# Second attention of 32 heads: layer norm statistics by two summing passes of ScalarE, VectorE's sums a step later and its output additions last

## The chip, the cores and the metric

One core of a Trainium2 chip runs the whole program in one launch. The core has TensorE (PE: matrix products and transposes into PSUM), VectorE (DVE), ScalarE (ACT), GpSimd (POOL, which doesn't read PSUM) and SyncE (SP, which issues the DMAs). Each engine works through its own list of instructions in order, and they wait for each other by semaphores. The metric is the device time of one execution in microseconds (us).

## The reference, cut to what matters

The program is eight gated residual blocks on `x` (32 x 64 x 512, float32): cross attention or feed forward, each as `x = x + tanh(gate) * block(layernorm(x))`, with `(x - mean) / sqrt(var + 1e-5)` as layer norm. The change lies in block 5, an attention of 32 query heads over 8 key/value heads with 16 columns each, and in the statistics that block 6 needs:

```
Q = layernorm(x) @ Wq + bq;  K = ctx @ Wk + bk;  V = ctx @ Wv + bv
scores = einsum('bhgqd,bhkd->bhgqk', Q, K) * 16 ** -0.5
y = einsum('bhgqk,bhkd->bhgqd', softmax(scores), V)
x = x + tanh(g_xattn[2]) * (y @ Wo + bo)
# block 6: a layer norm ahead of a layer norm with gain and bias, then two products
#          of operands rounded to 8 bits by row
h = layernorm2(layernorm(x), gamma, beta)
```

Two layer norms in a row need only the row's mean and variance of `x` once: block 6 uses mean and (var (1 + eps) + eps²)^-1/2.

## The kernel before

`x` stays in SBUF as 16 tiles `env.x[:, t, :]` of 128 rows x 512 (two batches of 64 rows each). The stage `attention2_phase` handles tiles in groups of ST = 4 and batches b = 0..31 one after the other, one per step s of a loop that every engine runs in its own words. Lists fix what is done in which step: `turns` (tile t is transposed), `project` (values, keys, or one of four query products of a group of 4 tiles), `out_tile` (the out projection of tile t is in step 2t + 4). Turned tiles are in the odd steps 3 to 17, and before them in the first steps; products of projections are in steps 0, 2 to 7, 10 to 15 and 18 to 22.

Step s on each engine:

- TensorE: turns the probabilities of b = s-2 (`turn_probs`, L1859) once GpSimd has scaled them; turns a tile (L1796); a projection (L1807 queries, L1816 keys, L1826 values); scores of b = s+1 (L1848), which go into the one PSUM buffer that `shift(s)` must have read; mixes b = s-2 with the values (L1872) into the `heads` bank; in even steps from 4 the out projection (L1884, L1888). `mix` of an even batch waits for `y_ready`, VectorE's last read of `heads`.
- VectorE: `shift(s)`: maxima (L2030) and subtraction (L2034); low parts of a turned tile (L2014); values out (L2024); `add_out`, the output tile added into `x` (L2054), in odd steps; `heads_low` in even ones (L2046); `normalized`, the tile that will be turned next (L2007); `total(s)`: sum of the exponentials (L2038) and reciprocal (L2042); then `moments` of a tile that is turned two steps later (L1993 to L2000) and `quant.moments` of the tile just added out (L1576 to L1581), both by `bn_stats` and `bn_aggr`.
- ScalarE: evicts the turned probabilities of b = s-2 (L1946), exponential of b = s (L1942), evictions of a turned tile (L1922), keys (L1931) or queries (L1937), in odd steps the high part of the heads (L1950), in steps 22 to 29 rounds a block of the next stage's weights (L1605).
- GpSimd: `block_keys(s+3)` (L1741), `normalize(s)` (the product of exponentials and reciprocals, L1756), `block_values` (L1749), low parts of weights (L1728, L1732), `norm` (variance to the power -1/2, L1723) and `quant.factors` (L1586), the same for block 6.

Ahead of the loop the first four tiles are normalized and turned while ScalarE and GpSimd split the weights into a high and a low bfloat16 part; the first projections wait for all of the low parts (`w_ready`). PSUM holds three banks (`ring`) that turns, projections and out projections use in turn; each is written again only when it has been evicted.

Of the kernel before, what the change touches and what calls it, by code (L numbers as in the profile page):

```python
# [15 lines left out]
ALU = mybir.AluOpType  # L16
# [1531 lines left out]
class QuantStart:  # L1548
# [3 lines left out]
    def __init__(self, nc, ctx, env, d):  # L1552
# [9 lines left out]
        self.stats = sb("stats", [P, 6])  # L1562
        self.mv = sb("mv", [P, NT, 2])
        self.ve = sb("ve", [P, NT])
        self.rr = sb("rr", [P, NT])
        self.in_, self.id_set, self.maxima, self.w_scaled, self.stats_done, self.mv_done, self.ve_ready = map(sem, (
            "in", "id", "maxima", "w_scaled", "stats", "mv", "ve"))
# [4 lines left out]
    def moments(self, dve, t, pace):  # L1572
        nc = self.nc
        if t:
            dve.wait_ge(self.mv_done, t)
        nc.vector.bn_stats(self.stats[:], self.env.x[:, t, :]).then_inc(self.stats_done, 1)  # L1576
        dve.wait_ge(self.stats_done, t + 1)
        nc.vector.memset(pace[:], 0.0)
        nc.vector.bn_aggr(self.mv[:, t, :], self.stats[:]).then_inc(self.mv_done, 1)
        dve.wait_ge(self.mv_done, t + 1)  # L1580
        nc.vector.tensor_scalar(self.ve[:, t:t + 1], self.mv[:, t, 1:2], 1.0 + EPS, EPS * EPS, ALU.mult, ALU.add)\  # L1581
            .then_inc(self.ve_ready, 1)
# [25 lines left out]
def attention2_phase(nc, env, d, quant):  # L1608

    scale = float(HD2) ** -0.5  # L1610
    with ExitStack() as ctx:
# [17 lines left out]
        pace = sb("pace", [P, 1])  # L1629
        stats = sb("stats", [P, 2, 6])  # L1630
        mv = sb("mv", [P, 2, 2])
# [22 lines left out]
        ln_link, var_ready, rstd_ready, tile_ready = map(sem, ("ln_link", "var", "rstd", "tile"))  # L1654
# [59 lines left out]
        def _(pool):  # L1714
# [203 lines left out]
        def _(act):  # L1918
            def turned(t):
# [45 lines left out]
            for s in range(STEPS2):  # L1965
# [14 lines left out]
                if s % 2 and 3 <= s < B + 3:  # L1980
                    heads_out((s - 3) // 2)
                if 22 <= s < 22 + 2 * KC:
                    quant.round_weights(act, s - 22)

        @block.vector
        def _(dve):
# [3 lines left out]
            def moments(t):  # L1990
                if t >= 2:
                    dve.wait_ge(tile_ready, t - 1)
                nc.vector.bn_stats(stats[:, t % 2, :], env.x[:, t, :]).then_inc(ln_link, 1)  # L1993
                dve.wait_ge(ln_link, 2 * t + 1)
                nc.vector.memset(pace[:], 0.0)
                nc.vector.bn_aggr(mv[:, t % 2, :], stats[:, t % 2, :]).then_inc(ln_link, 1)
                dve.wait_ge(ln_link, 2 * t + 2)
                if t >= 2:
                    dve.wait_ge(rstd_ready, t - 1)
# [1495 lines left out]
```

## Time and profile before

| | us |
|---|---|
| median of 3 runs | 2641.6 (2641.15 to 2644.24) |
| the profiled execution | 2642.5, span 2640.7 |
| busy in the span: PE / DVE / ACT / POOL | 2313.2 / 1856.0 / 1300.5 / 1093.2 |
| in 1382 to 1620 us: PE / DVE / ACT / POOL | 194.50 / 181.39 / 93.36 / 99.84 of 238 |
| granted TensorE clock, mean of the span / of 1382 to 1620 us | 0.957 / 0.91 |

The span is the time between the first and the last instruction of the profiled execution. All later times are microseconds from its start; the stage starts at 1347.9. A row of a timeline gives start, length, engine, line, operation, what it writes and reads, and in brackets the idle time of the engine just before it and what ended it. Matmul rows may cover several instructions (x8), and a few of them can be missing.

### The profile page before, as it was taken

Reading aid. Unit: us, or ns where it says so; the run is one execution under the profiler, and the core shown is the slowest. Engines: PE = TensorE matmul, PEld = TensorE weight load, DVE = VectorE, ACT = ScalarE, POOL = GpSimd, SP = SyncE. Lnnn points to the kernel's source line nnn. Section 1 sums busy time; section 2 is a strip of 40 time slices with the busy share of each in tenths; the row PEclk is TensorE's granted clock in tenths of the full one; section 3 lists DMA queues with packets and bytes.
Section 4 is the critical chain, followed back from the end, with each engine's and each line's share of the span. In section 5 each row is a group of like instructions: output and inputs, shape, how many; then the busy total and the mean of one; then the engine's idle time right before and its main releaser. Section 6 shows DMA issues by size and latency. Waiting matters only on the chain. (4 is left out here: it accounts for less than half of the span.)

```text
span 2640.7 us, 42869 instructions
## 1 busy us (share of the span) xinstructions
PE 2313.2 (88%) x16316; PEld 1263.7 (48%) x16496; DVE 1856.0 (70%) x3032; ACT 1300.5 (49%) x2526; POOL 1093.2 (41%) x900
## 2 busy tenths in 40 slices
PE   2899999999999999688878886758889887899998
PEld 1565555555555655345444443324444444334444
DVE  6576767767677766567657875828888884887765
ACT  3344444444444444345433343646767764456665
POOL 2233332323332321123335432555565554466665
PEclk9999999999999999799888998879999998899999
DMA  4110101010101000200010001010000000210000
GB/s 167 41 41 1 41 2 41 1 41 2 41 1 41 1 33 1 67 17 25 9 62 9 5 1 30 1 39 25 17 17 25 17 13 1 85 61 17 17 17 17
DMA packets 25713, 72.01 MB, mean 27 GB/s; under 512 B 3170, under 2 KB 12002, under 8 KB 23324
## 3 DMA queue, kind: packets, MB, share of 16 engines
q1 hardware_dynamic: 25500, 69.14, 7.4%
q8 instruction: 137, 2.24, 0.4%
q14 instruction: 76, 0.62, 0.1%
HBM read 63.89 MB, written 4.19 MB: 26 GB/s over the span
## 5 line engine op out<-in xcount | busy, mean ns | idle before, releaser
L524 PE MATMUL a_ring<-a_w,a_ot 128*128 128x512 bf16 x1504 | 336.9, 381 | 2.0 <-issue 0.3
L450 PE MATMUL a_ring<-x_high,a_w 128*128 128x512 bf16 x961 | 296.8, 380 | 1.6
L3134 PE MATMUL f_ring<-f_xt,f_wgu 128*128 128x512 bf16 x877 | 229.3, 381 | 3.3 <-ACT f_part L3207 0.7
L3297 DVE SCALAR_TENSOR_TENSOR f_part<-f_ring,f_s_cols,f_part 128x512 f32<-128x512 f32 x224 | 167.9, 749 | 89.8 <-ACT f_part L3207 86.7
L524 PEld LDWEIGHTS a_ring<-a_w,a_ot 128*128 128x128 bf16 x1536 | 146.0, 98 | 174.8 <-issue 9.5
L392 POOL TENSOR_TENSOR a_q_r<-a_q_se,a_minus_half 128x16 f32<-128x16 f32 x32 | 92.8, 2900 | 328.6 <-DVE a_q_se L706 328.6
L3207 ACT ACTIVATE f_part<-f_ring,f_s_cols 128x512 f32<-128x512 f32 x224 | 153.2, 685 | 118.1 <-PE f_ring L3134 118.0
L3071 POOL TENSOR_TENSOR f_part<-f_part 128x512 f32<-128x512 f32 x112 | 159.4, 1424 | 118.3 <-DVE f_part L3297 118.3
L450 PE MATMUL a_ring<-x_low,a_w 128*128 128x512 bf16 x512 | 194.3, 380 | 1.8 <-issue 0.2
L434 PE MATMUL a_ring<-a_w,ctx_high 128*128 128x256 bf16 x1024 | 171.9, 275 | 25.0 <-DVE a_w L743 21.8
L581 ACT ACTIVATE a_sc<-a_sc 128x1024 f32<-128x1024 f32 x32 | 33.8, 1057 | 314.5 <-DVE a_sc L651 314.5
L3147 PE MATMUL f_out<-f_wd,f_h 128*128 128x512 bf16 x657 | 178.3, 379 | 4.4 <-POOL f_h L3076 3.2
L383 POOL TENSOR_TENSOR a_sc<-a_sc,a_rden 128x1024 f32<-128x1024 f32 x32 | 60.8, 1901 | 275.2 <-DVE a_rden L658 275.2
L2579 POOL TENSOR_TENSOR a_qe<-a_qe,a_rqsum 128x1024 f32<-128x1024 f32 x64 | 121.7, 1901 | 126.6 <-DVE a_rqsum L2886 126.6
L450 PEld LDWEIGHTS a_ring<-x_high,a_w 128*128 128x128 bf16 x1024 | 100.3, 98 | 120.4 <-issue 7.4
L669 DVE TENSOR_TENSOR a_q<-a_ring,a_q 128x512 bf16<-128x512 f32 x128 | 88.3, 690 | 86.0 <-ACT a_q L575 85.8
L434 PE MATMUL a_ring<-a_w,ctx_low 128*128 128x256 bf16 x512 | 140.5, 274 | 0.0
L574 ACT ACTIVATE a_q_sq<-a_ring 128x512 f32<-128x512 f32 x128 | 76.4, 597 | 124.6 <-PE a_ring L450 124.6
L3134 PEld LDWEIGHTS f_ring<-f_xt,f_wgu 128*128 128x128 bf16 x896 | 85.6, 98 | 108.3 <-issue 4.7
L2865 DVE TENSOR_REDUCE a_nmax<-a_k 128x2 f32<-128x1024 f32 x64 | 78.3, 1223 | 71.2 <-PE a_k L2626 71.1
L434 PEld LDWEIGHTS a_ring<-a_w,ctx_high 128*128 128x128 bf16 x1024 | 98.3, 99 | 51.5 <-issue 22.6
L1756 POOL TENSOR_TENSOR a_sc<-a_sc,a_rden 128x1024 f32<-128x1024 f32 x32 | 60.8, 1901 | 142.1 <-DVE a_rden L2042 142.1
(378 smaller groups left out, 5507.0 us busy)
## 6 DMA issues: line engine op xcount, KB each, us to landing
staged<-in_w SPq DMA_DIRECT2D x8, 2560.0 KB, 23.1
staged<-in_f_w SPq DMA_DIRECT2D x14, 768.0 KB, 4.2
x_res<-in_x SPq DMA_DIRECT2D x4, 1024.0 KB, 10.1
ctx_f<-in_ctxT SPq DMA_DIRECT2D x4, 1024.0 KB, 14.7
e_c_f<-in_ctx SPq DMA_DIRECT2D x8, 512.0 KB, 3.5
last_rows_f<-in_ctx SPq DMA_DIRECT2D x16, 256.0 KB, 3.0
last_ct<-in_ctxT SPq DMA_DIRECT2D x16, 256.0 KB, 2.8
out_x<-x_res SPq DMA_DIRECT2D x16, 256.0 KB, 2.0
```

Of the source, the lines that this page charges most:

```text
L392: nc.gpsimd.tensor_tensor(q_r[:], q_se[:], minus_half[:], ALU.pow).then_inc(rq_ready, 1)
L434: last = nc.tensor.matmul(out[:, j * KVCOLS:(j + 1) * KVCOLS], env.ct[a][:, c, t * P:(t + 1) * P], wg[b][:, WKV0 + c * KVCOLS:WKV0 + (c + ...
L450: last = nc.tensor.matmul(out[:], wg[a][:, cols:cols + HD0], env.xt[b][:, c, (k % NS) * W:(k % NS + 1) * W], start=(c == 0 and i == 0), st ...
L524: last = nc.tensor.matmul(out[:], ot[a][:, h, t * P:(t + 1) * P], wg[b][:, WO0 + h * D:WO0 + (h + 1) * D], start=(h == 0 and i == 0), stop ...
L669: nc.vector.tensor_tensor(q[1][:, :, h, :], bank(n, k, QI + h)[:].rearrange("p (b s) -> p b s", s=S), q[0][:, :, h, :], ALU.subtract)\
L2579: nc.gpsimd.tensor_tensor(e, e, rqsum[:, n].unsqueeze(3).broadcast_to([P, 2, H3, HD3]), ALU.mult)\
L2865: nc.vector.tensor_reduce(nmax[:, t % 2, :, m], k_ps[:], AX.X, ALU.max, negate=True)\
L3071: nc.gpsimd.tensor_tensor(part[:, s % 2, i, 0, :], part[:, s % 2, i, 0, :], part[:, s % 2, i, 1, :], ALU.add).then_inc(summed, 1)
L3134: last = nc.tensor.matmul(bank(key)[:], wgu[:, c, i, k * P:(k + 1) * P], xt[p][:, n % 2, k, :], start=(p == 0), stop=(p == 1))
L3147: last = nc.tensor.matmul(out_ps[t][:], h[a][:, s % 3, t * P:(t + 1) * P], wd[b][:, c, :], start=(c == 0 and p == 0), stop=(c == C3 - 1 an ...
L3207: nc.scalar.activation(part[:, s % 2, i, k // 2, :], bank(key)[:], ACT.Copy, scale=s_cols[:, c, i, k:k + 1]).then_inc(act_out, 1)
L3297: nc.vector.scalar_tensor_tensor(acc, bank(key)[:], s_cols[:, s % C3, i, k:k + 1], acc, ALU.mult, ALU.add).then_inc(dve_out, 1)
```

## The change

Three edits, in `QuantStart`, in `attention2_phase` and in one use in the next stage.

1. The statistics of a tile are no longer computed on VectorE by `bn_stats`/`bn_aggr` (4 instructions) but on ScalarE by 3: a copy scaled by -1/512 that accumulates the row to minus the mean, a square with that as bias that accumulates the centred squares, and a 1-column copy to variance plus eps. The two large outputs go to an unused bfloat16 `scratch`. Users add `minus_mean` where they subtracted the mean. This holds for the 16 tiles normalized in this stage (`moments`) and the 16 output tiles (`quant.moments`). An output tile's statistics are now queued on ScalarE in the step after its addition, at the end of that step's list.
2. On VectorE `total` of batch s-1 stands right behind `shift(s)` instead of `total(s)` near the end of step s; `add_out` moves from before `heads_low` to the end of the step.
3. GpSimd's `norm` moves ahead of `normalize(s)` in its step and waits also for `tile_ready`; `quant.factors` comes two tiles later.

```diff
-    def moments(self, dve, t, pace):          # QuantStart
-        nc.vector.bn_stats(self.stats[:], self.env.x[:, t, :]).then_inc(self.stats_done, 1)
...
+    def moments(self, act, t, scratch):
+        nc, tile = self.nc, self.env.x[:, t, :]
+        nc.scalar.activation(scratch[:, 0, :], tile, ACT.Copy, scale=-1.0 / D, accum_out=self.minus_mean[:, t:t + 1])\
+            .then_inc(self.mean_done, 1)
+        act.wait_ge(self.mean_done, t + 1)
+        nc.scalar.activation(scratch[:, 1, :], tile, ACT.Square, bias=self.minus_mean[:, t:t + 1],
+                             accum_out=self.squares[:, t:t + 1]).then_inc(self.squares_done, 1)
+        act.wait_ge(self.squares_done, t + 1)
+        nc.scalar.activation(self.ve[:, t:t + 1], self.squares[:, t:t + 1], ACT.Copy, scale=(1.0 + EPS) / D,
+                             bias=EPS * EPS).then_inc(self.ve_ready, 1)
@@ gpsimd
             def norm(t):
                 pool.wait_ge(var_ready, t + 1)
+                if t >= 2:
+                    pool.wait_ge(tile_ready, t - 1)
...
                 if s + 3 < B:
                     block_keys(s + 3)
+                for t in turns.get(s + 2, ()):
+                    norm(t)
                 normalize(s)
...
-                for t in turns.get(s + 2, ()):
-                    norm(t)
-                if s >= 8 and s % 4 == 0:
-                    quant.factors(pool, s // 2 - 3)
-            for t in range(B // 2 - 3, NT, 2):
+                if s >= 12 and s % 4 == 0:
+                    quant.factors(pool, s // 2 - 5)
+            for t in range(B // 2 - 5, NT, 2):
                 quant.factors(pool, t)
@@ scalar (its moments(t) is like the one above, with two columns used in turn)
+            moments(0)
+            moments(1)
             act.wait_ge(env.staged.loaded["a2"], 16)
             for c in range(KC):
                 nc.scalar.activation(w[0][:, c, :], w_f[:, c, :], ACT.Copy).then_inc(w_high, 1)
+            moments(2)
+            moments(3)
             for t in turns[-2]:
                 turned(t)
...
                 queries_out(("q", 0, j))
+                if j < len(turns[-1]):
+                    moments(turns[-1][j])
             for t in turns[-1]:
                 turned(t)
+            for t in turns[0] + turns[1]:
+                moments(t)
             for s in range(STEPS2):
...
                     heads_out((s - 3) // 2)
+                for t in turns.get(s + 2, ()):
+                    moments(t)
+                if s - 2 in out_tile:
+                    act.wait_ge(dve_out, count["out", out_tile[s - 2]])
+                    quant.moments(act, out_tile[s - 2], scratch)
                 if 22 <= s < 22 + 2 * KC:
                     quant.round_weights(act, s - 22)
+            act.wait_ge(dve_out, count["out", NT - 1])
+            quant.moments(act, NT - 1, scratch)
@@ vector (all moments of the stage are gone here)
             def total(b):
+                if b:
+                    dve.wait_ge(rden_ready, b)
                 dve.wait_ge(ex_done, b + 1)
...
                 if s < B:
                     shift(s)
+                if 1 <= s <= B:
+                    total(s - 1)
                 for t in turns.get(s - 1, ()):
                     turned_low(t)
                 if project.get(s - 1, "-")[0] == "v":
                     values_out(project[s - 1])
-                if s - 1 in out_tile:
-                    add_out(out_tile[s - 1])
                 if s % 2 == 0 and 4 <= s < B + 4:
                     heads_low((s - 4) // 2)
                 for t in turns.get(s + 1, ()):
                     normalized(t)
-                if s < B:
-                    total(s)
-                for t in turns.get(s + 2, ()):
-                    moments(t)
                 if s - 1 in out_tile:
-                    dve.wait_ge(dve_out, count["out", out_tile[s - 1]])
-                    quant.moments(dve, out_tile[s - 1], pace)
+                    add_out(out_tile[s - 1])
```

VectorE in an odd step late in the loop and the start of the next, before: maxima and shift, addition of the output tile, sum and reciprocal, four instructions of statistics, then the even step's maxima.

```order
L2030 TENSOR_REDUCE a_mx<-a_s 128x16
L2034 TENSOR_TENSOR a_sc<-a_s,a_mx 128x1024
L2054 SCALAR_TENSOR_TENSOR x_res<-a_ring,tanh_gates,x_res 128x512
L2038 TENSOR_REDUCE a_den<-a_sc 128x16
L2042 RECIPROCAL a_rden<-a_den 128x16
L1576 BN_STATS quant_stats<-x_res 128x6
L1578 MEMSET a_pace 128x1
L1579 BN_AGGR quant_mv<-quant_stats 128x2
L1581 TENSOR_SCALAR quant_ve<-quant_mv 128x1
L2030 TENSOR_REDUCE a_mx<-a_s 128x16
L2034 TENSOR_TENSOR a_sc<-a_s,a_mx 128x1024
L2046 TENSOR_TENSOR a_y<-a_heads,a_y 128x2x4x64
```

The same two steps after (L2048 and L2052 are maxima and shift, L2058 and L2062 sum and reciprocal, L2074 the addition, L2066 the low part of the heads):

```order
L2048 TENSOR_REDUCE a_mx<-a_s 128x16
L2052 TENSOR_TENSOR a_sc<-a_s,a_mx 128x1024
L2058 TENSOR_REDUCE a_den<-a_sc 128x16
L2062 RECIPROCAL a_rden<-a_den 128x16
L2074 SCALAR_TENSOR_TENSOR x_res<-a_ring,tanh_gates,x_res 128x512
L2048 TENSOR_REDUCE a_mx<-a_s 128x16
L2052 TENSOR_TENSOR a_sc<-a_s,a_mx 128x1024
L2058 TENSOR_REDUCE a_den<-a_sc 128x16
L2062 RECIPROCAL a_rden<-a_den 128x16
L2066 TENSOR_TENSOR a_y<-a_heads,a_y 128x2x4x64
```

The statistics are gone, the sum is that of the batch before and stands behind the shift, and the addition is last in its step.

ScalarE at the start of the stage, before: the weights' high parts, then evictions of turned tiles, keys and queries.

```order
L1956 ACTIVATE a_w<-staged 128x768 x4
L1922 ACTIVATE a_xt<-a_ring 128x4x128 x4
L1931 ACTIVATE a_kt<-a_ring,a_qk_bias 128x512
L1937 ACTIVATE a_q<-a_ring,a_qk_bias 128x8x64 x4
L1922 ACTIVATE a_xt<-a_ring 128x4x128
L1942 ACTIVATE a_sc<-a_sc 128x1024
L1972 ACTIVATE a_wo<-a_wo_f 128x512 x2
```

After, from the second tile's statistics on (the first tile's three instructions stand ahead of them; L1974 is the weights' split, L1938 the eviction of turned tiles):

```order
L1924 ACTIVATE a_scratch,a_minus_mean<-x_res 128x512
L1927 ACTIVATE a_scratch,a_squares<-x_res,a_minus_mean 128x512
L1932 ACTIVATE a_var_eps<-a_squares 128x1
L1974 ACTIVATE a_w<-staged 128x768 x4
L1924 ACTIVATE a_scratch,a_minus_mean<-x_res 128x512
L1927 ACTIVATE a_scratch,a_squares<-x_res,a_minus_mean 128x512
L1932 ACTIVATE a_var_eps<-a_squares 128x1
L1924 ACTIVATE a_scratch,a_minus_mean<-x_res 128x512
L1927 ACTIVATE a_scratch,a_squares<-x_res,a_minus_mean 128x512
L1932 ACTIVATE a_var_eps<-a_squares 128x1
L1938 ACTIVATE a_xt<-a_ring 128x4x128 x4
L1947 ACTIVATE a_kt<-a_ring,a_qk_bias 128x512
```

Two tiles' statistics now stand ahead of the split and two between the split and the first evictions.

GpSimd in the first steps of the loop, before (L1741 block of keys, L1756 product of probabilities, L1749 block of values, L1723 norm):

```order
L1741 TENSOR_TENSOR a_k_block<-a_kt,a_g_mask 128x256
L1756 TENSOR_TENSOR a_sc<-a_sc,a_rden 128x1024
L1749 TENSOR_TENSOR a_v_block<-a_v,a_v_mask 128x2x4x128
L1723 TENSOR_TENSOR a_rstd<-a_var_eps,a_minus_half 128x1
L1741 TENSOR_TENSOR a_k_block<-a_kt,a_g_mask 128x256
L1756 TENSOR_TENSOR a_sc<-a_sc,a_rden 128x1024
L1732 TENSOR_TENSOR a_wo<-a_wo_f,a_wo 128x512 x2
```

After (L1743, L1758, L1751 and L1725 are the same four):

```order
L1743 TENSOR_TENSOR a_k_block<-a_kt,a_g_mask 128x256
L1725 TENSOR_TENSOR a_rstd<-a_var_eps,a_minus_half 128x1
L1758 TENSOR_TENSOR a_sc<-a_sc,a_rden 128x1024
L1751 TENSOR_TENSOR a_v_block<-a_v,a_v_mask 128x2x4x128
L1743 TENSOR_TENSOR a_k_block<-a_kt,a_g_mask 128x256
L1725 TENSOR_TENSOR a_rstd<-a_var_eps,a_minus_half 128x1
L1758 TENSOR_TENSOR a_sc<-a_sc,a_rden 128x1024
```

The norm stands ahead of the product in its step, no longer behind it; the block of values still stands behind the product.

## Rows read from the trace of the kernel before

**Rows 1.** By stretch of the stage: length, busy us of each engine, granted clock

```profile
1460.00:1500.00 40.00, 38.88 (x284) 22.07 (x283) 33.58 (x61) 16.34 (x22) 19.00 (x17) 0.97 0.00 1
...
1444.00:1449.00 5.00, 4.67 (x18) 1.48 (x12) 3.81 (x5) 0.00 (x0) 3.14 (x3) 0.55 0.23 52
```

**Rows 2.** Waits in 1382 to 1620 us: who waited for whom, us in total, times, longest

```profile
PE a_s L1848 <- DVE a_sc L2034: 31.8, 11, 4.3
```

**Rows 3.** Timeline of two steps: start, length, engine, line, operation, idle before

```profile
1549.64 2.76 PE L1888 MATMUL a_ring<-a_wo,a_y 128*128 128x512 bf16 x12
...
1552.24 1.04 PE L1859 MATMUL a_t<-ident,a_sc 128*128 128x128 f32 x8
...
1553.31 1.02 ACT L1946 ACTIVATE a_pt<-a_t 128x1024 f32<-128x1024 f32 x1 [4.22 <-PE a_t L1859]
...
1554.23 1.05 ACT L1942 ACTIVATE a_sc<-a_sc 128x1024 f32<-128x1024 f32 x1
...
1555.32 1.22 DVE L2038 TENSOR_REDUCE a_den<-a_sc 128x16 f32<-128x1024 f32 x1 [2.12 <-ACT a_sc L1942]
...
1556.74 0.64 DVE L1576 BATCH_NORM_STATS2 quant_stats<-x_res 128x6 f32<-128x512 f32 x1
...
1558.95 1.23 DVE L2034 TENSOR_TENSOR a_sc<-a_s,a_mx 128x1024 f32<-128x1024 f32 x1
...
1560.32 1.35 PE L1848 MATMUL a_s<-a_k_block,a_q 64*128 64x256 f32 x8 [4.27 <-DVE a_sc L2034]
...
1561.60 1.08 PE L1872 MATMUL a_heads<-a_pt,a_v_block 128*32 128x256 f32 x8
```

**Rows 4.** Timeline of VectorE, shifts of batches 4, 20, 22 and 30

```profile
1410.94 1.23 DVE L2034 TENSOR_TENSOR a_sc<-a_s,a_mx 128x1024 f32<-128x1024 f32 x1
...
1532.83 1.22 DVE L2034 TENSOR_TENSOR a_sc<-a_s,a_mx 128x1024 f32<-128x1024 f32 x1
...
1545.60 1.23 DVE L2034 TENSOR_TENSOR a_sc<-a_s,a_mx 128x1024 f32<-128x1024 f32 x1
...
1601.36 1.23 DVE L2034 TENSOR_TENSOR a_sc<-a_s,a_mx 128x1024 f32<-128x1024 f32 x1
```

**Rows 5.** Groups by line in 1340 to 1625 us: busy, mean ns, idle before

```profile
L2046 DVE TENSOR_TENSOR a_y<-a_heads,a_y 128x512 bf16<-128x512 f32 x16 | 10.9, 683 | 1.5 <-ACT a_y L1950 1.4
...
L1756 POOL TENSOR_TENSOR a_sc<-a_sc,a_rden 128x1024 f32<-128x1024 f32 x32 | 60.8, 1901 | 142.1 <-DVE a_rden L2042 142.1
...
L1749 POOL TENSOR_TENSOR a_v_block<-a_v,a_v_mask 128x1024 f32<-128x1024 f32 x4 | 9.5, 2363 | 0.0
```

**Rows 6.** Timeline of TensorE at full clock: projections, scores, mixing

```profile
1368.76 10.52 PE L1807 MATMUL a_ring<-a_xt,a_w 128*128 128x512 bf16 x47
...
1450.84 1.13 PE L1848 MATMUL a_s<-a_k_block,a_q 64*128 64x256 f32 x8
...
1451.91 0.64 PE L1872 MATMUL a_heads<-a_pt,a_v_block 128*32 128x256 f32 x8
```

**Rows 7.** Groups by line of ScalarE, whole program

```profile
L1972 ACT ACTIVATE a_wo<-a_wo_f 128x512 bf16<-128x512 f32 x4 | 2.3, 613 | 0.0
...
L2370 ACT ACT_TABLE_LOAD x1 | 1.3, 1283 | 0.0
```

**Rows 8.** Timeline of ScalarE in the next attention: reading the accumulator

```profile
1759.41 0.19 ACT L2776 ACTIVATION_READ_ACCUMULATOR a_kexp<-a_k,a_nmax 128x1 f32 x1
```

**Rows 9.** Timeline of the stage's start

```profile
1347.87 3.04 ACT L1956 ACTIVATE a_w<-staged 128x768 bf16<-128x768 f32 x4 [3.27 <-PEq L46]
...
1354.04 6.60 POOL L1728 TENSOR_TENSOR a_w<-staged,a_w 128x768 bf16<-128x768 f32 x4
...
1354.17 1.78 DVE L2007 TENSOR_SCALAR a_tiles<-x_res,a_mv,a_rstd 128x512 f32<-128x512 f32 x1 [0.51 <-POOL a_rstd L1723]
...
1381.24 1.22 DVE L2030 TENSOR_REDUCE a_mx<-a_s 128x16 f32<-128x1024 f32 x1 [6.99 <-PE a_s L1848]
```

**Rows 10.** Timeline of the stage's end: its last instruction

```profile
1628.85 0.70 POOL L1586 TENSOR_TENSOR quant_rr<-quant_ve,quant_minus_half 128x2 f32<-128x2 f32 x1 [11.47 <-DVE quant_ve L1581]
```

More of the change, by code:

```diff
@@ L1561, in __init__ @@
         self.minus_half = sb("minus_half", [P, 2])
-        self.stats = sb("stats", [P, 6])
-        self.mv = sb("mv", [P, NT, 2])
+        self.minus_mean = sb("minus_mean", [P, NT])
+        self.squares = sb("squares", [P, NT])
         self.ve = sb("ve", [P, NT])
         self.rr = sb("rr", [P, NT])
-        self.in_, self.id_set, self.maxima, self.w_scaled, self.stats_done, self.mv_done, self.ve_ready = map(sem, (
-            "in", "id", "maxima", "w_scaled", "stats", "mv", "ve"))
+        self.in_, self.id_set, self.maxima, self.w_scaled, self.mean_done, self.squares_done, self.ve_ready = map(sem, (
+            "in", "id", "maxima", "w_scaled", "mean", "squares", "ve"))
     def load(self, sp):
         sp.dma_start(self.gains, self.d["f2_reps"][:, 0:2, :]).then_inc(self.in_, 16)
-    def moments(self, dve, t, pace):
-        nc = self.nc
-        if t:
-            dve.wait_ge(self.mv_done, t)
-        nc.vector.bn_stats(self.stats[:], self.env.x[:, t, :]).then_inc(self.stats_done, 1)
[L1577 to L1582, printed above, removed]
+    def moments(self, act, t, scratch):
[8 more added lines that the diff above has]
+                             bias=EPS * EPS).then_inc(self.ve_ready, 1)
     def factors(self, pool, t):
@@ L1628, in attention2_phase @@
         minus_half = sb("minus_half", [P, 1])
-        pace = sb("pace", [P, 1])
-        stats = sb("stats", [P, 2, 6])
-        mv = sb("mv", [P, 2, 2])
+        minus_mean = sb("minus_mean", [P, 2])
+        squares = sb("squares", [P, 2])
+        scratch = sb("scratch", [P, 2, D], BF16)
         var_eps = sb("var_eps", [P, 2])
@@ L1653, in attention2_phase @@
         ring_full, act_out, dve_out, turned_high = map(sem, ("ring_full", "act_out", "dve_out", "turned_high"))
-        ln_link, var_ready, rstd_ready, tile_ready = map(sem, ("ln_link", "var", "rstd", "tile"))
+        mean_done, squares_done, var_ready, rstd_ready, tile_ready = map(sem, (
+            "mean", "squares", "var", "rstd", "tile"))
         v_moved, v_block_ready, k_block_ready = map(sem, ("v_moved", "v_block", "k_block"))
@@ L1918, in _, with moments @@
         def _(act):
+            def moments(t):
+                if t >= 2:
+                    act.wait_ge(tile_ready, t - 1)
+                nc.scalar.activation(scratch[:, 0, :], env.x[:, t, :], ACT.Copy, scale=-1.0 / D,
+                                     accum_out=minus_mean[:, t % 2:t % 2 + 1]).then_inc(mean_done, 1)
+                act.wait_ge(mean_done, t + 1)
+                nc.scalar.activation(scratch[:, 1, :], env.x[:, t, :], ACT.Square, bias=minus_mean[:, t % 2:t % 2 + 1],
+                                     accum_out=squares[:, t % 2:t % 2 + 1]).then_inc(squares_done, 1)
+                act.wait_ge(squares_done, t + 1)
+                if t >= 2:
+                    act.wait_ge(rstd_ready, t - 1)
+                nc.scalar.activation(var_eps[:, t % 2:t % 2 + 1], squares[:, t % 2:t % 2 + 1], ACT.Copy, scale=1.0 / D,
+                                     bias=EPS).then_inc(var_ready, 1)
             def turned(t):
@@ L1988, in _ @@
             flat = lambda a: a.rearrange("p h j g s -> p (h j g) s")
[L1990 to L1999, printed above, removed]
-                nc.vector.tensor_scalar(var_eps[:, t % 2:t % 2 + 1], mv[:, t % 2, 1:2], EPS, None, ALU.add)\
-                    .then_inc(var_ready, 1)
             def normalized(t):
@@ L2006, in normalized @@
                 dve.wait_ge(rstd_ready, t + 1)
-                nc.vector.tensor_scalar(tiles[:, t % 2, :], env.x[:, t, :], mv[:, t % 2, 0:1],
-                                        rstd[:, t % 2:t % 2 + 1], ALU.subtract, ALU.mult).then_inc(tile_ready, 1)
+                nc.vector.tensor_scalar(tiles[:, t % 2, :], env.x[:, t, :], minus_mean[:, t % 2:t % 2 + 1],
+                                        rstd[:, t % 2:t % 2 + 1], ALU.add, ALU.mult).then_inc(tile_ready, 1)
             def turned_low(t):
@@ L2055, in add_out @@
                                                ALU.mult, ALU.add).then_inc(dve_out, 1)
-            moments(0)
-            moments(1)
             for t in turns[-2]:
                 normalized(t)
-                if t + 2 < ST:
-                    moments(t + 2)
             for t in turns[-2]:
                 turned_low(t)
-            for t in turns[-1]:
-                moments(t)
             dve.wait_ge(w_in, 16 * LOADS)
@@ L2078, in _ @@
             for t in turns.get(0, ()):
-                moments(t)
                 normalized(t)
-            for t in turns.get(1, ()):
-                moments(t)
             for s in range(STEPS2):
@@ L2207, in quantized_phase @@
         biases = sb("biases", [P, 2, D])
-        gains, w_f, w_s, mv, rr = quant.gains, quant.w_f, quant.w_s, quant.mv, quant.rr
+        gains, w_f, w_s, rr = quant.gains, quant.w_f, quant.w_s, quant.rr
         w_t = sb("w_t", [P, 2, KC, D], BF16)
```

6 lines of the change are left out of this document (3 added, 3 removed).

## The prediction

> **What bounds the kernel now.** The change touches one of six stages, the second attention, so after the page, where TensorE is the busiest engine, I read the view by stretches. The stage runs from 1347.9 us to the last factor's end at 1629.55 us. Where it projects queries in every step TensorE is busy 38.88 of 40 us at a granted clock of 0.97; in a stretch without projections it ran at 0.55, close to the lower level (1.2 GHz of 2.4), where TensorE had just waited for scores and heads [rows 1]. The stage is therefore not one case: part of it is TensorE's own work, part is waiting. The waits name it: scores (L1848) waited 31.8 us for VectorE's shift (L2034) [rows 2].
>
> The timeline of two steps late in the stage shows a closed loop [rows 3]. Out projection (1549.64), transposes (1552.24), ScalarE's eviction (1553.31), behind it in ScalarE's queue the exponential of the odd step (1554.23), only then VectorE's sum (1555.32) with its reciprocal, the statistics of the output tile (1556.74), the even step's maxima and shift (1558.95), and only then scores (1560.32, after 4.27 us of idle), mixing (1561.60) and the next out projection. Added up by the starts: 2.6 + 1.07 + 0.92 + 1.09 + 1.42 + 0.96 (statistics) + 1.25 + 1.37 + 1.28 + 1.0 = 12.96, and 13.35 is what this pair took from shift to shift (1545.60 to 1558.95, [rows 4]). Sum and statistics stand in that loop.
>
> **The sum over the stage** goes by the shift of batch b. Those of b = 4 and b = 30 start at 1410.94 and 1601.36 [rows 4], 13 pairs of steps, 190.4 us, 14.65 a pair.
>
> *1. The sum a step later.* VectorE no longer waits for the exponential: in step s it shifts b = s, then sums b = s-1, whose exponential is long over. The loop through ScalarE opens. Two are left. The first: scores are full (call this 0), maxima and shift of the even step 1.25 + 1.2 = 2.45, sum and reciprocal 1.42, low part of the heads 0.69 [rows 3, 5], giving 4.6; mixing needs that last one (y_ready) and ends at 5.3, the out projection (12 x 0.22 with its bias row, 2.9) at 8.2, transposes 0.95 more, scores 1.13 [rows 6]: 10.3 us a pair. ScalarE's pieces in such a pair are 2 x 1.02 + 2 x 1.05 + 0.6 + one tile of statistics; they lie beside it. The second loop is scores 1.25, shift 2.45, sum 1.42, GpSimd's product 1.9 [rows 5], transposes 1.04: 8.1 for two steps, so the later sum costs nothing until TensorE reaches the transposes in order, where the product has ended by 3.4 after the shift.
>
> *2. Pairs with projections.* TensorE's own work: per pair 5.2 (transposes 1.04, scores 1.13, mixing 0.64, twice, less 0.07 of overlap at each), 2.9 out projection, 2.65 for every projection (10.52 / 4) [rows 6], 0.5 where a tile is turned. Two projections and a turn are 14.0, without a turn 13.5, one projection 10.75. VectorE's part there (2 x 3.9 + 0.75 + 0.69 + 0.68 + 0.54 = 10.5) and ScalarE's (4.1 + 2 x 0.68 + 1.2 + 2 tiles of statistics = 10.4) lie beside it. Two pairs (b = 8 and 16) have a turn, no projection and the values' eviction on VectorE ahead of the heads (two halves, each taken like the 0.68 of L2046): 10.3 + 0.5 + 1.4 + 0.7 = 12.9.
>
> From b = 4 to 30: 5 x 14.0 + 2 x 13.5 + 2 x 12.9 + 10.75 + 3 x 10.3 = 164.5 instead of 190.4: **-26.0**. Most of it comes from the six pairs with one projection or none; where TensorE is packed there is 0.5 to 1 us a pair.
>
> *3. Statistics on ScalarE.* Removed from VectorE: 31 times (0.66 + 0.3), on the path only inside the sum above. Added on ScalarE, per tile: a copy of 128x512 with fixed scale 0.61, of which 0.50 till the next starts, the accumulator's read 0.19, the same with a column as bias, taken 0.08 longer, 0.58 + 0.19, a 128x1 operation taken like that read, about 0.2 [rows 7, 8], and two waits on its own result, about 0.05 each: **1.85 us** for 1.05. Not shown by this trace is a wait of ScalarE on its own accumulator: from 0 to 0.4 each gives 1.75 to 2.6. I take 1.85, next to the rows.
>
> *4. The start* pays for it. Before, ScalarE split the weights at 1347.87 while VectorE took the statistics. Now two tiles go ahead of the split on ScalarE (3.7), the split (3.04), two tiles behind it (3.7); GpSimd has all four norms ahead of its 6.60 us of low weight parts, which began at 1354.04 and now begin at 1347.9 + 3.7 + 3.04 + 3.7 + 0.8 = 1359.1 [rows 9]. Values' projection starts at 1365.8 instead of 1360.7: +5.1. Tile 5 is needed by VectorE ahead of its first maxima; its statistics are queued on ScalarE behind the last query eviction and tile 4's (+1.85 + 0.7 norm + 0.55, against maxima at 1381.24 that waited only for scores): +2.5. Then block_values(0), which ran on GpSimd behind the product of b = 0, now is behind a sum that waits for the second shift. VectorE's values_out stands in its queue before shift 2 and waits for it. In absolute times: maxima 0 start at 1388.9, the shift ends at 1391.35; TensorE's turn of tile 5, values' projection and scores 1 follow, shift 1 ends at 1395.8; sum 1.45, product 1.90, block of values 2.35 [rows 5], values out 1.4, tile 0.5, maxima and shift 2.45: shift 2 ends at 1405.9. From there to the end of shift 4 it is TensorE's work of a pair without out projection (5.2 + 5.3 + 2 turns = 11.5; worked through by queue 11.2), so shift 4 starts at 1415.9 for 1410.94 [rows 4]. At b = 4: **+5.0**.
>
> *5. The end.* From the last even shift (1601.36 + 1.23) the kernel before needs 26.95 us to the last factor, which ends at 1629.55 [rows 10]. After: out projection ends 5.8 after it, transposes and eviction 7.75, exponential 31 8.8, sum 10.3, heads 11.0, mixing 11.7, out 14.6, transposes 15.6, eviction 16.6, mixing 17.3, heads in two parts 18.65, out 21.5, addition 22.3, statistics 24.2, factor 24.95: **-2.0**. Of what is won, the last tile's statistics give back 0.8 (1.85 for 1.05).
>
> *6. At nothing:* the product of an output tile's factors two steps later (last needed in the next stage), `add_out` behind the rest (its ring bank is asked for again some 5 us later), the added waits on tile_ready and rden_ready, long met. If ScalarE were full the first would show in evictions.
>
> Sum: -26.0 + 5.0 - 2.0 = -23.0 on the profiled execution's 2642.5 gives 2619.5; the median of before is 0.9 lower. **Forecast 2620 us.**
>
> **A rule weighed.** VectorE's normalization of a tile took 1.78 us where it started 0.13 us into GpSimd's weight work, next to 0.54 us for the same operation elsewhere in the stage, its median [rows 9]. The Trainium skill, "SBUF — State Buffer", section "SBUF: two separate sides", says the two engines share a pair of ports under a lock that the earlier one holds for its whole instruction. By that rule the trace agrees. It speaks against this order: before, the tile was normalized with GpSimd idle, now some 2.8 us after the shift, inside the product's 1.5 to 3.4. By the row up to 0.6 us on VectorE in eight pairs; in these TensorE is the longer one, so the sum stays, and if all of it showed it would be 8 x 0.6 = 4.8.
>
> **Rivals.**
> A. *ScalarE's queue.* With 2.6 us a tile the start costs 5 x 0.75 more (four tiles and tile 5), the end 0.75: 2624. For it: no row shows that wait. Against: accumulator reads in a chain take 0.1 us net.
> B. *TensorE stays packed better and its clock stays up.* A pair with two projections once took 12.8 (1532.83 to 1545.60, [rows 4]) where I reckon 13.5; 7 pairs x 0.9 less: 2613.
> C. *The late product.* If TensorE reaches the transposes before GpSimd's product in each pair without projections and waits there, and the lower clock comes with the wait (mixing 1.08 for 0.64, [rows 3, 6]), each of these six pairs loses 1.8: +11: 2631.
> D. *Slower than before.* ScalarE pays a table load of 1.28 us, as the next stage does once [rows 7], before the square and again before the exponential or evictions: a tile costs 4.4 us and its queue sets the pace. Start +17.7; pairs with two projections become ScalarE's (6.7 + 8.8 = 15.5), seven times 1.6; two others 1.3; end +0.6: -26 + 11.2 + 2.6 + 0.6 + 17.7 = +6: 2649. It decides from about 4.15 us a tile. Against: the changed kernel's order has no table load in this stage, and the first attention has squares (L574) and exponentials (L581) in turn after the program's one load at L224. (The Trainium skill, "ScalarE: Activation LUTs", section "Table sets: the hidden batching unit", says that functions come in named sets and each change of set is paid; by that rule 62 loads would be added if the two were in different sets, and the trace shows they share one.)
> E. *It doesn't open the loop:* some wait that I overlook still ties the even shift to the exponential, pairs keep their length and only start and end move: 2642.5 + 5 - 2 = 2645. Little for it, since in the changed order the sum stands behind the next shift.
>
> **Chances.** Forecast 0.53, A 0.12, B 0.16, C 0.12, D 0.03, E 0.04. Range 2609 to 2635: it takes in forecast, A, B and C, each with about 4 us of error in a worked term; D, E and the edges are left out. A change of 0.2% (5.3 us) is what a measurement here can tell. Faster (forecast, A, B, C) 0.93, same (E) 0.04, slower (D) 0.03.
>
> **What would show it.** Maxima (was L2030) idle for scores rather than the sum idle for the exponential; pairs near 10.3 late in the stage and near 14 in the middle; TensorE's first values projection near 1365.8; a tile of statistics of 1.85 on ScalarE; values_out waiting some 3.5 us for v_block once; the next stage starting near 1607. Wrong it is if pairs without projections stay over 12, or the start loses over 10 us.

## The result, and the profile after

| | before | after |
|---|---|---|
| median (range) | 2641.91 (2641.15 to 2644.24) | 2625.61 (2623.9 to 2633.08), 4 runs |
| ratio | | 0.994 [0.9927, 0.9952] |
| stage, from its first instruction to the next stage's first load | 282.6 | 266.0 |

Faster by 16 us; 2620 was forecast, with 2609 to 2635 as the range. The profiled execution happens to be the longest of the four, 2633.1 us. Its stage starts at 1352.5 instead of 1347.9, and outside the stage, in code that the change leaves alone, it is some 7 us longer than the kernel before. So stages are compared below by their length, and places in them by the time since the stage's start; a second profile of the same kernel (c0 below) has a stage of 265.5 with the same pairs within 0.15 us. "A pair" is the time from one even shift to the next.

| | predicted | after | before |
|---|---|---|---|
| shift 4, since the stage's start | 68.0 | 73.7 | 63.1 |
| from shift 4 to shift 30 | 164.5 | 165.5 | 190.4 |
| from shift 30 to the next stage | 27.1 | 26.8 | 29.1 |
| pairs late in the stage | 10.3 | 10.1 | 14.1 |

The waits of the kernel after, 1370 to 1620 us (waited in all, times, longest):

```profile
POOL a_sc L1758 <- DVE a_rden L2062: 82.7, 32, 5.4
ACT a_pt L1962 <- PE a_t L1861: 56.0, 20, 6.3
DVE a_mx L2048 <- PE a_s L1850: 36.1, 17, 5.7
```

TensorE's wait for the shift, 31.8 us before [rows 2], is no longer among the largest (8.1 in the groups by line below), and VectorE now waits where it was to wait, at the maxima (L2048) for scores. The sum's wait for the exponential falls from 31.2 us to 2.2. Groups by line, 1352 to 1620 us:

```profile
L2058 DVE TENSOR_REDUCE a_den<-a_sc 128x16 f32<-128x1024 f32 x32 | 38.7, 1209 | 2.2 <-ACT a_sc L1958 2.2
L1850 PE MATMUL a_s<-a_k_block,a_q 64*128 64x256 f32 x256 | 36.3, 401 | 8.5 <-DVE a_sc L2052 8.1 <-ACT a_q L1953 0.3
...
L2025 DVE TENSOR_SCALAR a_tiles<-x_res,a_minus_mean,a_rstd 128x512 f32<-128x512 f32 x16 | 14.7, 920 | 29.9 <-POOL a_rstd L1725 29.9
```

The timeline of VectorE and TensorE in a pair late in the stage (rows of other engines left out), which answers to [rows 3]:

```profile
1590.52 1.23 DVE L2048 TENSOR_REDUCE a_mx<-a_s 128x16 f32<-128x1024 f32 x1 [1.20 <-PE a_s L1850]
...
1591.78 1.23 DVE L2052 TENSOR_TENSOR a_sc<-a_s,a_mx 128x1024 f32<-128x1024 f32 x1
...
1592.92 1.21 DVE L2058 TENSOR_REDUCE a_den<-a_sc 128x16 f32<-128x1024 f32 x1
...
1593.15 1.14 PE L1850 MATMUL a_s<-a_k_block,a_q 64*128 64x256 f32 x8 [0.97 <-DVE a_sc L2052]
...
1594.34 0.63 DVE L2066 TENSOR_TENSOR a_y<-a_heads,a_y 128x512 bf16<-128x512 f32 x1
...
1595.02 0.64 PE L1874 MATMUL a_heads<-a_pt,a_v_block 128*32 128x256 f32 x8 [0.73 <-DVE a_y L2066]
...
1596.13 2.54 PE L1890 MATMUL a_ring<-a_wo,a_y 128*128 128x512 bf16 x11 [0.16 <-issue]
...
1598.51 1.04 PE L1861 MATMUL a_t<-ident,a_sc 128*128 128x128 f32 x8
```

The sum (L2058) starts as the shift ends, with no idle time ahead of it. The low part of the heads (L2066) stands behind it, and mixing waits for that. This is the first of the two loops in the prediction's item 1, and the bound of these pairs.

One tile's statistics on ScalarE at the stage's start, and the next tile's first pass:

```profile
1352.53 0.63 ACT L1924 ACTIVATE a_scratch<-x_res 128x512 bf16<-128x512 f32 x1 [3.27 <-PEq L46]
1353.07 0.19 ACT L1924 ACTIVATION_READ_ACCUMULATOR a_scratch<-x_res 128x1 f32 x1
1353.28 0.72 ACT L1927 ACTIVATE a_scratch<-x_res,a_minus_mean 128x512 bf16<-128x512 f32 x1
1353.91 0.19 ACT L1927 ACTIVATION_READ_ACCUMULATOR a_scratch<-x_res,a_minus_mean 128x1 f32 x1
1354.13 0.20 ACT L1932 ACTIVATE a_var_eps<-a_squares 128x1 f32<-128x1 f32 x1
1354.24 0.61 ACT L1924 ACTIVATE a_scratch<-x_res 128x512 bf16<-128x512 f32 x1
```

1.71 us a tile, and no table load: between squares and evictions none stands in the stage.

### The profile page after: what moved, and what is told of

Read it like the earlier page. It is cut to its first block and busy times, and to the rows that moved or that the text cites. A ratio compares the mean times of both kernels' runs of the same rounds, so it can differ in the third digit from the quotient of the medians.

```text
span 2631.3 us, 42929 instructions
## 1 busy us (share of the span) xinstructions
PE 2310.9 (88%) x16316; PEld 1263.2 (48%) x16496; DVE 1831.8 (70%) x2904; ACT 1351.3 (51%) x2686; POOL 1094.8 (42%) x900
## 5 line engine op out<-in xcount | busy, mean ns | idle before, releaser
L383 POOL TENSOR_TENSOR a_sc<-a_sc,a_rden 128x1024 f32<-128x1024 f32 x32 | 60.9, 1902 | 275.3 <-DVE a_rden L658 275.3
L2788 ACT ACTIVATE a_qe<-a_qe 128x1024 f32<-128x1024 f32 x64 | 67.7, 1057 | 95.3 <-DVE a_qe L2882 95.3
## 6 DMA issues: line engine op xcount, KB each, us to landing
x_res<-in_x SPq DMA_DIRECT2D x4, 1024.0 KB, 10.2
```

## The experiments

Stage lengths and pairs come from one profile each, and medians stand before them. What the two say of a gain differs by up to some 4 us: the stage starts between 1346.2 and 1352.5 us in these profiles, behind code that is the same in all of them (1346.5 and 1352.5 for one and the same kernel). Comparisons of less than 5 us therefore rest on the stage and its pairs. From one profile of a kernel to the next the pairs repeat within 0.15 us and the stage within 0.5 (266.0 and 265.5 for the changed kernel, 249.9 twice for that of e8 and e10). The kernel before ran beside each set: 2642.2 for c0 to e3, 2643.6 for e4 to e6 and e8, 2642.5 for the others.

**c0: the changed kernel once more**

> The changed kernel once more, to have its time against the kernel before in more rounds and the length of the stage in a second trace. Stage length here and below is from the first ScalarE instruction of the second attention to the first instruction of the stage behind it: 282.6 us before, 266.1 after. If the 7 us that the first trace of the changed kernel shows outside the stage are scatter of that execution, the stage is again 266.1 (within 0.5) and the median is 2642 - 16.5 = 2625.5. If they belong to the change, they are there again.

2624.1 us, ratio 0.9938 [0.9924, 0.9952]; stage 265.5. The median falls by 18.2, the stage by 17.1: the stage holds the gain, and the 7 us outside it in the first profile are not there again.

**e1: only the sum a step later**, in the kernel before (GpSimd's norm ahead of its product, without which the order would lock)

```
 def total(b):
+    if b:
+        dve.wait_ge(rden_ready, b)
...
                     shift(s)
+                if 1 <= s <= B:
+                    total(s - 1)
...
-                if s < B:
-                    total(s)
```

> The kernel before with the sum alone a step later (and GpSimd's norm ahead of its product, which that order needs); all statistics stay on VectorE. Theory: the opened loop is the gain and the statistics on ScalarE only cost at the start. Pairs of steps from b = 4 to 30 as in the changed kernel, 165.5 us (VectorE's odd steps are up to 1.9 longer, but beside TensorE); no later first projection; block_values still behind the later sum, so about +4.3 at b = 4; end 3.1 shorter. Stage 282.6 - 24.9 + 4.3 - 3.1 = 259, some 7 us under the changed kernel, about 2618. Rival: the freed time of VectorE is what shortened the pairs; then pairs without projections keep 1 to 2 us more and the stage is 266 or longer.

2622.4, ratio 0.9929 [0.9916, 0.9943]; stage 258.5, shift 4 at 63.5, from there to shift 30 167.4. In the stage one moved pair of instructions brings 24 us, 7 more than the whole change; the medians show 1.7 of these 7, with ranges that overlap. The stage is the 259 that was expected, but its parts are not: shift 4 comes 0.4 us later than before instead of 4.3, the pairs from there to shift 30 take 1.9 more than expected, and the end is 1.4 shorter than before instead of 3.1.

**e2: only the statistics on ScalarE**, sum and additions in their old places

> The changed kernel with the sum and the output additions back in their old places on VectorE; statistics on ScalarE. Theory: the loop through ScalarE's exponential stays, less 0.96 a pair; start and end pay as in the changed kernel (+8.8 at b = 2, 0.8 at the end). Stage about 282.6 - 9 + 8.8 + 0.8 = 283, so no gain at all. Rival (relief of VectorE is the gain): well under 275.

2634.8, ratio 0.9977 [0.9966, 0.9987]; stage 273.4. Shift 4 comes at 70.1 instead of 63.1, from there to shift 30 174.4 instead of 190.4. The expected 283 missed. While the loop of [rows 3] is closed, the statistics are a member of it (0.96 us in the prediction's own sum), and without them late pairs go from 14.1 to 13.2; but that is only 3.0 of the 16.0 us. Some 11 lie in the pairs of b = 8 and 16 and the two behind them: 17.3, 15.2, 17.0 and 14.8 us before, 13.1, 12.5, 15.3 and 12.4 here. There TensorE's waits for the shift are shorter (2.30, 2.39, 2.89 and 1.95 us before; 1.08, 0.41, 1.08 and 1.00 here), and mixing is at full clock in the first of these pairs; the expectation had no term for them. The wait for the exponential stays, 1370 to 1620 us in the waits of e2:

```profile
DVE a_den L2058 <- ACT a_sc L1958: 29.9, 21, 2.2
```

Between shifts 4 and 30 the later sum alone is worth 23.0, the statistics alone 16.0, both 24.9. They take away the same waiting; the parts of this change do not add up.

**e3: the changed kernel with the first seven tiles' statistics on VectorE**

> The changed kernel with the statistics of the first seven tiles, those ahead of the loop, on VectorE by bn_stats and bn_aggr (one more small operation a tile for minus the mean); all others stay on ScalarE. Theory: the first projection starts where it did before (4.3 us earlier) and the first shift 6 us earlier, everything behind is the same: stage 260. Rival: what is won at the start is lost again at tile 7's statistics and the block of values, stage 264 to 266.

2622.0, ratio 0.9924 [0.9909, 0.9939]; stage 259.2, shift 0 at 33.3 instead of 40.7. No run of it lay above the lowest of c0 (2623.35 against 2623.49). Shift 4 comes at 63.8, 9.4 us earlier than in c0 and 0.7 later than in the kernel before, so the start's price is the statistics queued ahead of weights and evictions on ScalarE. Of the 9.4 us the pair of b = 16 (15.7 instead of 14.2) and the end (28.3 instead of 26.8) take back 3.1.

**e4: turned_low ahead of the sum**

```
+                for t in turns.get(s - 1, ()):
+                    turned_low(t)
                 if 1 <= s <= B:
                     total(s - 1)
-                for t in turns.get(s - 1, ()):
-                    turned_low(t)
```

> The changed kernel with one exchange: turned_low stands ahead of total in VectorE's list. Theory (the pair from shift 2 to shift 4 is long because the queries' product of step 3 waits for turned_low of tile 7, which stands behind the sum; that wait was 2.61 us, the sum with its reciprocal 1.47): the wait falls to about 1.2, the pair from 16.4 to about 14.9, and the stage from 265.5 to about 264. If the lower clock goes with the shorter wait, up to 1.7 us more. Rival (the pair is TensorE's own work at the lower clock whatever it waits for): the pair stays within 0.4 us of 16.4.

2628.3 in 2 runs; stage 265.9. The pair 2 to 4 does what the theory says, clock included: 13.1 instead of 16.3, the wait 0.93 us and the product at full clock. The pair 0 to 2 takes 0.6 more, so shift 4 comes 2.6 us earlier. TensorE's timeline of e4:

```profile
1413.06 2.75 PE L1809 MATMUL a_ring<-a_xt,a_w 128*128 128x512 bf16 x11 [0.93 <-DVE a_xt L2032]
```

The same product in the changed kernel:

```profile
1419.47 4.39 PE L1809 MATMUL a_ring<-a_xt,a_w 128*128 128x512 bf16 x11 [2.61 <-DVE a_xt L2032]
```

The stage is no shorter all the same, where 264 was expected. The pair of b = 16 takes 15.5 instead of 14.2 and the end 28.4 instead of 26.8. TensorE in the pair of b = 16, c0:

```profile
1508.40 1.08 PE L1874 MATMUL a_heads<-a_pt,a_v_block 128*32 128x256 f32 x8 [2.75 <-DVE a_y L2066]
1509.41 0.60 PE L1886 MATMUL a_ring<-a_bo,a_ones 3*128 3x512 bf16 x1
1510.34 3.29 PE L1890 MATMUL a_ring<-a_wo,a_y 128*128 128x512 bf16 x11 [0.33 <-issue]
1513.47 1.04 PE L1861 MATMUL a_t<-ident,a_sc 128*128 128x128 f32 x8
```

and the same stretch of e4:

```profile
1506.78 1.08 PE L1874 MATMUL a_heads<-a_pt,a_v_block 128*32 128x256 f32 x8 [2.75 <-DVE a_y L2066]
1507.79 0.60 PE L1886 MATMUL a_ring<-a_bo,a_ones 3*128 3x512 bf16 x1
1508.72 4.65 PE L1890 MATMUL a_ring<-a_wo,a_y 128*128 128x512 bf16 x11 [0.33 <-issue]
1513.21 1.04 PE L1861 MATMUL a_t<-ident,a_sc 128*128 128x128 f32 x8
```

The instructions, the wait (2.75) and the lower clock in mixing (1.08 for 0.64) are equal. Counted from each stage's start (1346.50 in c0, 1347.56 in e4), e4 gets here 2.7 us earlier, its out projection is slow for longer, and it leaves 1.3 earlier. The last out projection takes the rest: 2.76 us in c0, 4.45 in e4, after the same wait of 1.13. A lead of under 3 us that TensorE brings to places where it waits can be taken back there by the clock.

**e5: heads_low right behind the shift**

> The changed kernel with heads_low right behind the shift, ahead of total, turned_low and values_out. Theory (in pairs without projections the loop is TensorE's: scores, shift 2.45, sum 1.42, low part 0.69, mixing, out projection, transposes, and the sum is in it only by its place): these pairs go from 10.13 us to about 8.9 and the pairs of b = 8 and b = 16 from 14.2 to between 12.0 and 12.8; the stage from 265.5 to about 258. Rival (the later sum delays GpSimd's product, and the transposes wait for it as long as mixing waited before): pairs stay above 9.8 and the stage above 263.

2622.2, ratio 0.9924 [0.9905, 0.9942]; stage 262.1, where 258 was expected. Late pairs 9.33 instead of 10.13 (8.9 expected), the pair of b = 8 11.7 instead of 14.3, that of b = 16 12.9 instead of 14.2; the pairs behind them take back 1.2 and 0.6, and the end 1.1 (its last out projection took 4.45 us instead of 2.76). That the sum's place ahead of the heads bounds those pairs is confirmed; what ends them now is the last eviction of probabilities, in TensorE's timeline of e5:

```profile
1592.15 0.64 PE L1874 MATMUL a_heads<-a_pt,a_v_block 128*32 128x256 f32 x8 [1.11 <-ACT a_pt L1962]
...
1595.46 0.64 PE L1874 MATMUL a_heads<-a_pt,a_v_block 128*32 128x256 f32 x8 [1.20 <-ACT a_pt L1962]
```

**e6: the sum of b = 0 in step 0**

> The changed kernel, but the sum of b = 0 stays in step 0 as in the kernel before. Theory (block_values(0) on GpSimd stands behind the product of b = 0, and VectorE's values_out in step 2 waited 3.85 us for it): that wait goes, the pair from shift 0 to shift 2 shortens from 16.4 to about 13.5, and the stage from 265.5 to about 262.5. Rival (TensorE's projections of the first steps set this pair): the wait goes and the stage stays within 0.7 us of 265.5.

2627.8 in 2 runs; stage 266.6. The pair 0 to 2 takes 13.7 instead of 16.2, as expected; the next takes 17.4 instead of 16.3, the pair of b = 8 15.4 instead of 14.3, the end 28.1. Neither theory nor rival: the wait was on the path, and what it gave was taken back later, as in e4. The queries' product of step 3 waits 2.86 us and takes 5.2 until scores start, 4.3 in c0; the out projection of the pair of b = 8 takes 4.54 instead of 4.22 and the last one 4.08 instead of 2.76.

**e7: 1.1 us more on ScalarE for each of 24 tiles**

> The changed kernel with two further copies of 128x512 on ScalarE ahead of the statistics of tiles 7 to 15 and of the output tiles but the last; their outputs are not used. That is 24 tiles at 1.71 + 1.1 = 2.8 us, the price at which a rival of the prediction saw ScalarE's queue in the way. Theory (behind the first tiles ScalarE's statistics lie beside other work): the stage grows by under 3 us from 265.5, and pairs without projections stay at 10.13. Rival (ScalarE's queue delays evictions and exponentials): 24 x 1.1, up to 26 us more.

2628.3 in 2 runs; stage 266.1, 0.6 more than c0, for 48 added copies that are busy for 30.0 us; late pairs 10.13. From tile 7 on ScalarE has room for 2.8 us a tile. The first tiles and the last, where rival A had its price, were left as they were.

**e8: e3, e4, e5 and e6 together**

> The changed kernel with four edits: the statistics of the first seven tiles on VectorE as before the change, heads_low right behind the shift, turned_low ahead of total, and the sum of b = 0 in step 0. Theory (each takes away a cost of its own: 6.3 us of start, about 7 of sums in TensorE's loop, 1.5 and 3 in the first pairs): the stage falls from 265.5 to about 249, the median to about 2608. Rival (the edits take away the same waits, above all at the start): the stage stays above 255.

2612.0, ratio 0.9881 [0.9864, 0.9897]; stage 249.9, 15.6 shorter than c0. The pair 0 to 2 takes 13.7, 2 to 4 14.2, late pairs 9.33. Tried alone, e3 was worth 6.3 us of stage, e5 3.4, e4 -0.4 and e6 -1.1, which is 8.2 in all; together they bring 15.6, so some of them are worth more beside the others. Which ones was not tried. From shift 4 on no out projection is slow (rows of 2.54 or 2.76 us for all 16), and the granted clock is 1.00 from 1410 to 1597 us, where c0 has 0.98 (1419 to 1612).

**e9: no statistics moved, orders alone**, in the kernel before (GpSimd's norm ahead of its product as in e1)

```
                     shift(s)
+                if s % 2 == 0 and 4 <= s < B + 4:
+                    heads_low((s - 4) // 2)
                 for t in turns.get(s - 1, ()):
                     turned_low(t)
+                if 2 <= s <= B:
+                    total(s - 1)
                 if project.get(s - 1, "-")[0] == "v":
                     values_out(project[s - 1])
+                for t in turns.get(s + 1, ()):
+                    normalized(t)
+                if s == 0:
+                    total(0)
                 if s - 1 in out_tile:
                     add_out(out_tile[s - 1])
-                if s % 2 == 0 and 4 <= s < B + 4:
-                    heads_low((s - 4) // 2)
-                for t in turns.get(s + 1, ()):
-                    normalized(t)
-                if s < B:
-                    total(s)
```

> The kernel before, all statistics on VectorE, with orders alone changed: each sum a step later except that of b = 0, heads_low right behind the shift, turned_low ahead of the sum, the additions behind the rest, GpSimd's norm ahead of its product. Theory (once the sum is out of TensorE's loop, VectorE's own work is the bound of pairs without projections: per pair 2 x 3.9 + 0.69 + 0.66 + 0.96 = 10.1 with the statistics, 9.15 without): these pairs take about 10.1 instead of 9.33, the six of them with one projection or none lose about 4 us in all, the stage takes about 253 against 249.9 with the later tiles' statistics on ScalarE. Rival (statistics stand behind everything that others wait for, and VectorE catches up): pairs of 9.33 and a stage within 1 us of 249.9, so that moving statistics off VectorE is worth nothing anywhere.

2611.5, ratio 0.9876 [0.9859, 0.9892]; stage 249.0. Late pairs take 9.86, not the 10.1 of the theory and not the 9.33 of the rival: VectorE bounds them, with 0.2 us less a pair than I added up; in e9's view by stretches (us, busy time of PE, PEld, DVE, ACT and POOL, clock) it is busy 29.25 of 30 us:

```profile
1545.00:1575.00 30.00, 25.58 (x189) 14.73 (x190) 29.25 (x43) 17.77 (x24) 15.81 (x14) 1.00 0.01 1
```

The end takes 25.4 where e8's takes 26.2, and shift 4 comes at 60.9 instead of 62.6. The stage is 249.0 where 253 was expected, and the granted clock from shift 4 on is 1.00 (1412 to 1600 us), against 0.91 in the kernel before (1410 to 1630).

**e10: e8 once more, beside e9**

> The kernel of e8 once more, beside e9 on one chip: stage 249.9, ratio to before 0.988 within 0.002. If e9's theory holds, its median lies about 3 us above this one's.

2610.5, ratio 0.9882 [0.9865, 0.9898]; stage 249.9. The expected 3 us between e9 and this one are not there: e9's median lies 1.0 above, with ranges that overlap, and its stage is 0.9 shorter. Both are 31 to 32 us faster than before and about 13 faster than the change. The half microsecond a pair that ScalarE's statistics bring late in the stage is given back at its start and end, so moving statistics off VectorE, here those behind the first seven tiles, is worth nothing measurable once the orders are right.

## Why the prediction was right, and which terms were off

*Item 1, the sum:* right in mechanism and size. Late pairs 10.13 to 10.18 for 10.3, waits in the places named, and e1, with all statistics on VectorE, has the same late pairs: the later sum alone is enough for them.

*Item 2, pairs with projections:* 13.8 to 13.9 for 14.0, 13.36 for 13.5, 10.77 for 10.75 (the terms listed for the first two add up to 13.9 and 13.4, nearer still). The two of b = 8 and 16 took 14.3 and 14.2 for 12.9; in them TensorE waits 2.75 us for the low part of the heads and then does part of the out projection at the lower clock (4.22 and 3.30 us, for 2.5 to 2.8 elsewhere), for b = 16 mixing too (1.07 for 0.64). That clock was not in the sum. In all 165.5 for 164.5.

*Item 3, statistics:* 1.71 us a tile for 1.85. The terms that I listed add up to 1.76, not 1.85, and the rest of the difference is in the small operations, which overlap their neighbours: 1354.13 starts one of 0.20 and the next pass starts 0.11 later.

*Item 4, the start, is the step that was mis-sized: +5.0 was predicted, +10.6 measured* (+10.2 in c0). This is over the 10 us that the prediction itself named as a sign of being wrong; the time stayed in the range because the larger term, the pairs, was only 1 us off. Most of the start's price is the statistics: shift 4 comes 0.4 us later than before with the later sum alone (e1), 7.0 with the statistics alone (e2). Up to shift 2 the sum held: first values projection since the stage's start 17.1 for 17.9, shift 0 +6.3 for +7.6, shift 2 at 57.3 for 56.8 (this one by luck in part, since the pair 0 to 2 took 16.3 for 14.5), and values_out's wait was there:

```profile
1406.55 1.39 DVE L2042 TENSOR_TENSOR a_v<-a_ring,a_v_bias 64x512 f32<-64x512 f32 x2 [3.85 <-POOL a_v_block L1751]
```

Then the pair 2 to 4 took 16.4 instead of 11.2. VectorE in step 3:

```profile
1416.15 1.23 DVE L2052 TENSOR_TENSOR a_sc<-a_s,a_mx 128x1024 f32<-128x1024 f32 x1
...
1417.29 1.21 DVE L2058 TENSOR_REDUCE a_den<-a_sc 128x16 f32<-128x1024 f32 x1
...
1418.53 0.25 DVE L2062 RECIPROCAL a_rden<-a_den 128x16 f32<-128x16 f32 x1
1418.70 0.63 DVE L2032 TENSOR_TENSOR a_xt<-a_ring,a_xt 128x512 bf16<-128x512 f32 x1
```

The queries' product of step 3 needs turned_low of tile 7 (L2032), and the sum that was moved stands ahead of it. I had counted the pair as TensorE's own work and did not ask what else of VectorE's list stood behind the moved sum. The product waited 2.61 and then took 4.39 for 2.65, at the lower clock; the keys' product before it was slow as well (in c0 3.7 us, for 2.65). These three add up to 5.4 us, about the 5.2 that were missing. With turned_low ahead of the sum (e4) the wait falls to 0.93 and the pair to 13.1.

The wait was not new, and this is where the term went wrong: the kernel before has it in the same pair, which took 14.6 there, and the prediction put it at nothing without a reason. The queries' product of step 3 in the kernel before:

```profile
1404.21 4.37 PE L1807 MATMUL a_ring<-a_xt,a_w 128*128 128x512 bf16 x11 [3.29 <-DVE a_xt L2014]
```

and in e1, where the pair took 14.5:

```profile
1410.00 2.75 PE L1809 MATMUL a_ring<-a_xt,a_w 128*128 128x512 bf16 x11 [3.13 <-DVE a_xt L2016]
```

e1 has the sum ahead of turned_low and a longer wait than the changed kernel, yet its product ran at full clock. So the sum's place is shown as the cause of 1.7 us of the wait (e4), while the slow product does not follow from the wait alone, and what decides it stays open.

*Item 5, the end:* -2.3 for -2.0. *Item 6, edits at nothing:* e7 shows ScalarE's queue with room to spare, and e1, which leaves `add_out` and `quant.factors` in their old places, has the same late pairs; no run tried these two moves by themselves.

*The rule weighed.* The normalization of a tile (L2025) takes 0.92 us on average for 0.63 before, and where it starts inside GpSimd's product it takes what the row of the start showed [rows 9]:

```profile
1412.52 1.90 POOL L1758 TENSOR_TENSOR a_sc<-a_sc,a_rden 128x1024 f32<-128x1024 f32 x1 [5.00 <-DVE a_rden L2062]
...
1412.90 1.80 DVE L2025 TENSOR_SCALAR a_tiles<-x_res,a_minus_mean,a_rstd 128x512 f32<-128x512 f32 x1
```

So the lock that the Trainium skill describes ("SBUF — State Buffer", section "SBUF: two separate sides") agrees with this trace. Added up it is 4.6 us on VectorE (14.7 for 10.1), and where TensorE is packed none of it shows: those pairs took 13.8 to 13.9.

*Rivals.* A: a tile cost 1.71 in the start, not 2.6. B's 12.8 us pair did not return: no pair with two projections was under 13.3 in either profile of the changed kernel. The 12.8 of before stands right behind a pair of 14.8, and the two together are 27.5, more than the 27.0 that I reckoned for them. (The rival's price should have been 0.7 a pair by its own row, not 0.9, so some 2615.) C is refuted, the transposes waited 2.2 us in all for the product. D and E: no table load, and the loop did open.

## What to carry to other kernels

When an instruction is moved ahead in one engine's list, price everything that then stands behind it there, not only what it waited for: here the sum's new place cost the late pairs 0.8 us each (e5) and made one queries' product wait 1.7 longer (e4). Before a wait is left out of a sum, look for it in the trace of before: the one that was missed stood there. Two edits that shorten the same loop don't add, so try each alone: the cheap one, an order, made the stage 7 us shorter than the two together. And a few microseconds that TensorE gains early can be lost again where it waits later: of 2.6 us in e4 and 1.4 in e6 nothing was left at the end of the stage, of 9.4 in e3 6.3 was.

## What was not expected of the hardware

- One out projection, that of the pair of b = 16, took 3.29 us in c0, 4.65 in e4 and 4.84 in e1 and e3, after the same wait of 2.75 us and the same instructions ahead of it. The clock did not come back after the same amount of work: from mixing to the end of the out projection the granted clock was 0.66 in c0 (1508.40 to 1513.47) and 0.52 in e4 (1506.78 to 1513.21). The last out projection took 2.76 us in c0 and 4.45 in e4 and e5 after the same wait of 1.13; in e1 and e3 it took 2.76, and the first out projection after shift 30 was slow instead (3.29 for 2.54). Why it falls on one and not on another is open.
- Three operations in a chain on ScalarE, each waiting for the accumulator of the one before, cost 1.71 us for a 128x512 tile, 1.35 of it the two passes: the read of 0.19 us starts 0.09 before the pass is over by its row, and the waits for its own result show 0.5 us of idle time each over 16 tiles.
